# Self-attention over 128-row tiles: four of sixteen evacuations on ScalarE, register scales, split masked copies and spread statistics

**Trace summary.** How to read it: one execution, slowest core, us unless ns; L and a number is a source line. 1 busy time by engine, 2 the same in 40 slices (tenths; PEclk the granted TensorE clock), 3 DMA queues, 4 the chain that set the end, 5 groups by cost and what they waited for, 6 DMA issues and landing times.

```text
span 1452.0 us, 28740 instructions
## 1 busy us (share of the span) xinstructions
PE 1186.2 (82%) x10519; PEld 791.6 (55%) x10519; DVE 1005.8 (69%) x1631; ACT 820.7 (57%) x1576; POOL 606.3 (42%) x772
## 2 busy tenths in 40 slices
PE   5899999999899986777777767677756777699998
PEld 4666666666577653454555545455444444346665
DVE  3677788877322247999999999999959788622211
ACT  3566677766421247888888878888834444321110
POOL 1233243333100006888888888888723323200000
PEclk8999999999999998999999999999965555589999
DMA  8200001100000100000000000000000000000000
GB/s 222 97 1 2 2 16 59 46 1 1 1 1 0 58 1 1 2 0 0 0 0 0 1 1 0 0 0 0 0 1 1 1 1 1 0 0 15 15 14 15
DMA packets 17951, 20.93 MB, mean 14 GB/s; under 512 B 2067, under 2 KB 16341, under 8 KB 17621
## 3 DMA queue, kind: packets, MB, share of 16 engines
q1 hardware_dynamic: 17877, 19.88, 4.4%
HBM read 15.68 MB, written 4.19 MB: 14 GB/s over the span
## 4 chain that ended last, share of the span: by engine, by line
PE 54%; DVE 19%; issue 14%; ACT 7%; POOL 3%; POOLq 3%; DVEq 1%; DMA 0%; ACTq 0%
PE TP L546 9%; DVE nmx L1364 8%; PE MP L643 8%; PE SP L794 8%; PE MP L557 5%; PE MP L574 4%; PE SP L664 4%; PE SP L713 4%; PE MP L504 3%; PE SP L524 3%; POOLq L388 2%; ACT ET L942 2%; POOL E L389 2%; DVE ET L1376 2%; PE SP L692 2%
## 5 line engine op out<-in xcount | busy, mean ns | idle before, releaser
L1364 DVE TENSOR_REDUCE nmx<-SP 128x1 f32<-128x1024 f32 x256 | 311.8, 1218 | 14.3 <-PE SP L713 13.7
L996 ACT ACTIVATE hT<-SP,nms,sim_scale 128x1024 f32<-128x1024 f32 x256 | 308.2, 1204 | 12.1
L389 POOL TENSOR_SCALAR E<-hT,rfac 128x1024 f16<-128x1024 f32 x256 | 286.4, 1119 | 43.5 <-issue 43.5
L713 PE MATMUL SP<-kq,ET 128*128 128x512 bf16 x512 | 167.9, 413 | 98.6 <-ACT hT L996 94.3
L723 PEld LDWEIGHTS TP<-ident,E 128*128 128x128 f16 x2048 | 141.7, 104 | 97.6 <-POOL E L389 58.3
L723 PE MATMUL TP<-ident,E 128*128 128x128 f16 x2048 | 170.7, 231 | 16.0 <-POOL E L389 15.2
L1376 DVE TENSOR_SCALAR ET<-TP 128x1024 bf16<-128x1024 f16 x256 | 173.8, 679 | 1.8 <-PE TP L723 1.6
L942 ACT ACTIVATE ET<-TP 77x512 f32<-77x512 f32 x192 | 108.6, 590 | 89.2 <-PE TP L546 89.2
L348 POOL TENSOR_TENSOR E<-E,rec 128x1232 f32<-128x1232 f32 x32 | 72.0, 2251 | 169.7 <-DVE rec L1155 102.2
L348 POOL TENSOR_TENSOR hT<-hT,rec 128x1232 f32<-128x1232 f32 x32 | 72.3, 2260 | 168.0 <-DVE rec L1155 110.6
L557 PE MATMUL MP<-ET,VC 77*32 77x128 f32 (+1 forms) x1792 | 101.1, 286 | 29.5 <-ACT ET L942 16.7
(11 more groups left out here) (199 smaller groups left out, 2122.0 us busy)
## 6 DMA issues: line engine op xcount, KB each, us to landing
X<-in_x SPq DMA_DIRECT2D x4, 512.0 KB, 7.6
big<-in_L_xattn_W SPq DMA_DIRECT2D x2, 1024.0 KB, 11.8
scratch<-AT SPq DMA_DIRECT2D x4, 512.0 KB, 2.8
A<-scratch SPq DMA_DIRECT2D x2, 1024.0 KB, 5.4
big<-in_L_xattn_ff_w SPq DMA_DIRECT2D x1, 2048.0 KB, 7.5
out<-X SPq DMA_DIRECT2D x4, 512.0 KB, 2.9
w_L_xattn_ff_w<-in_L_xattn_ff_w SPq DMA_DIRECT2D x1, 1024.0 KB, 8.9
hT<-in_L_xattn_Wk SPq DMA_DIRECT2D x3, 256.0 KB, 6.8
```

Of the source, the lines that this page charges most:

```text
L389: g.tensor_scalar(RN[:, i, :], EX[:, i, :], rfac[:, i:i + 1], HROUND, ALU.mult, ALU.add).then_inc(signal("sa_rn"), 1)
L713: mm = pe.matmul(SP[:, 2 * (h % 2) + c, :], QM[:, h, :], KT1[:, h // HH, b * S + c * 512:b * S + (c + 1) * 512], start=True, stop=True)
L996: s.activation(EX[:, h % SAB, :], SP[:, 2 * (h % 2):2 * (h % 2) + 2, :].rearrange("p a n -> p (a n)"), ACT.Exp, bias=nms[:, h % 2:h % 2 + ...
L1364: v.tensor_reduce(nmx[:, h % 2:h % 2 + 1], SP[:, 2 * (h % 2):2 * (h % 2) + 2, :].rearrange("p a n -> p (a n)"), AX, ALU.max, negate=True). ...
```

**Timings so far.**

| what | value |
|---|---|
| median time | 1452.7 us |
| profiled execution, its own time | 1453.98 us |
| its span | 1452.0 us |
| busy over the span: PE, DVE, ACT, POOL | 82%, 69%, 57%, 42% |
| 600 to 960 us, inside the self-attention: row maxima (L1364) in it | 182 |
| four 80 us windows from 640 to 960 us: DVE busy | 76.82, 77.06, 77.31, 77.38 us |
| the same windows: ACT busy | 64.16, 65.96, 64.69, 66.41 us |
| the same windows: PE busy | 58.11, 58.40, 57.53, 58.32 us |
| the same windows: POOL busy | 65.36, 66.54, 65.82, 66.79 us |
| the same windows: granted TensorE clock | 0.91, 0.94, 0.94, 0.96 |

**Reference program.**

```python
def _fq(x, delta, zp, n_bits):
    xi = _round_ste(x / delta) + zp
    xq = jnp.clip(xi, 0.0, 2.0 ** n_bits - 1.0)
    return (xq - zp) * delta

def _attn(x, ctx, wq, wk, wv, wo, bo, dq, dk, dv, dw):
    ...                                   # q, k, v: (b, H, n, DH) from x and ctx
    sim = jnp.einsum('bhid,bhjd->bhij', _fq(q, dq, 128.0, 8), _fq(k, dk, 128.0, 8)) * SCALE
    attn = jax.nn.softmax(sim, axis=-1)
    out = jnp.einsum('bhij,bhjd->bhid', _fq(attn, dw, 0.0, 8), _fq(v, dv, 128.0, 8))
    out = out.transpose(0, 2, 1, 3).reshape(b, n, D)
    return out @ wo + bo

h1 = _ln(x, ln1_g, ln1_b)
x = _attn(h1, h1, a1_wq, a1_wk, a1_wv, a1_wo, a1_bo, d_q1, d_k1, d_v1, d_w1) + x
h2 = _ln(x, ln2_g, ln2_b)                 # statistics of the new x
```

**Modification.** Heads with h % 8 in (3, 7), four of the sixteen, are evacuated by ScalarE in place of VectorE, after the exponential of head h+3: it writes relu(1279 - x), which is 255 minus the clipped value. TensorE makes up for it with eight more matmuls against a constant of -255 in the values of those heads, and the rows of the output weights that belong to them change sign once. The scale of L992 and L996 comes from a ScalarE register in place of a 128 x 1 tile. The masked copies are two one-input operations for each pair of heads in place of one two-input operation, and the tile loop of GpSimd is unrolled. The row statistics go to three successive steps, each waiting for the one before, with no drains.

```diff
+EVA = (3, 7)
...
+        def evacuations(h):
+            on_act = h % HH in EVA
+            own = [u for u in range(H) if (u % HH in EVA) == on_act]
+            return "sa_pta" if on_act else "sa_pt", own.index(h), len(own)
...
             def sa_mask(t, pair):
-                h, half = 2 * pair, 2 * pair // HH
-                g.tensor_tensor(QM[:, h:h + 2, :], QT1[:, half, bass.ds(t * P, P)].unsqueeze(1).broadcast_to((P, 2, P)),
-                                head_of16[:, h % HH:h % HH + 2].unsqueeze(2).broadcast_to((P, 2, P)), ALU.mult).then_inc(signal("sa_qm"), 1)
+                for h in (2 * pair, 2 * pair + 1):
+                    mm = g.tensor_scalar(QM[:, h, :], QT1[:, h // HH, t * P:(t + 1) * P], head_of[:, h % HH:h % HH + 1], 1.0, ALU.mult, ALU.mult)
+                mm.then_inc(signal("sa_qm"), 1)
...
-            with pool.Fori(1, T - 1) as t:
-                sa_tile(t, False)
-            sa_tile(T - 1, True)
+            for t in range(1, T):
+                sa_tile(t, t == T - 1)
...
+            def sa_evacuated(t, h):
+                if h < 0:
+                    t, h = t - 1, h + H
+                if isinstance(t, int) and t < 0:
+                    return
+                name, before, of = evacuations(h)
+                pe.wait_ge(signal(name), t * of + before + 1)
...
             def sa_transposes(t, h):
                 k = t * H + h
                 pe.wait_ge(signal("sa_rn"), k + 1)
-                if not (isinstance(t, int) and k < 2):
-                    pe.wait_ge(signal("sa_pt"), k - 1)
+                sa_evacuated(t, h - 2)
...
             def sa_values(b, t, h):
-                pe.wait_ge(signal("sa_pt"), t * H + h + 1)
+                sa_evacuated(t, h)
                 if h == 0:
                     pe.wait_ge(signal("sa_on"), t)
+                on_act = h % HH in EVA
                 for c in range(TB):
-                    mm = pe.matmul(MP[:, 0, h * HD:(h + 1) * HD], PT[:, h % 2, c * P:(c + 1) * P],
-                                   V1[:, b * TB + c, h * HD:(h + 1) * HD], start=c == 0, stop=c == TB - 1)
+                    v = V1[:, b * TB + c, h * HD:(h + 1) * HD]
+                    mm = pe.matmul(MP[:, 0, h * HD:(h + 1) * HD], PT[:, h % 2, c * P:(c + 1) * P], v, start=c == 0,
+                                   stop=c == TB - 1 and not on_act)
+                    if on_act:
+                        mm = pe.matmul(MP[:, 0, h * HD:(h + 1) * HD], neg255[:], v, start=False, stop=c == TB - 1)
                 mm.then_inc(signal("sa_pv"), 1)
...
+            sim_reg = act.alloc_register("sim_scale_bits")
+            act.reg_load(sim_reg, sim_scale[0:1, 0:1].bitcast(I32))
...
-                s.activation(nms[:, i:i + 1], nmx[:, i:i + 1], ACT.Copy, scale=sim_scale[:, 0:1]).then_inc(signal("sa_nms"), 1)
+                s.activation(nms[:, i:i + 1], nmx[:, i:i + 1], ACT.Copy, scale=sim_reg).then_inc(signal("sa_nms"), 1)
...
-                             bias=nms[:, h % 2:h % 2 + 1], scale=sim_scale[:, 0:1],
+                             bias=nms[:, i:i + 1], scale=sim_reg,
...
+            def sa_evacuate(t, h):
+                if h < 0:
+                    t, h = t - 1, h + H
+                if isinstance(t, int) and t < 0 or h % HH not in EVA:
+                    return
+                k = t * H + h
+                act.wait_ge(signal("sa_tp"), k + 1)
+                if not (isinstance(t, int) and k < 2):
+                    act.wait_ge(signal("sa_pv"), k - 1)
+                s.activation(PT[:, h % 2, :], TP16[h % 2], ACT.Relu, scale=-1.0, bias=cst1279[:]).then_inc(signal("sa_pta"), 1)
...
                     sa_exponentials(t, h)
+                    sa_evacuate(t, h - 3)
...
+            v.tensor_scalar(W["L3_xattn_a1_wo"][:], W["L3_xattn_a1_wo"][:], wo_sign[:], None, ALU.mult).then_inc(signal("wo_sign"), 1)
...
             def sa_evacuate(t, h):
                 k = t * H + h
+                if h % HH in EVA:
+                    return
...
-            def sa_statistics(t, i):
-                statistics(t, i, 1)
+            def sa_statistics(t, step):
+                if step == 0:
+                    v.bn_stats(bst[:, 0, :], row(X, t)).then_inc(signal("sa_bst"), 1)
+                elif step == 1:
+                    v.bn_aggr(mvt[:, 0, :], bst[:, 0, :]).then_inc(signal("sa_mvt"), 1)
+                else:
+                    v.tensor_copy(row(mv[1], t), mvt[:, 0, :]).then_inc(signal("mv1"), 1)
```

More of the change, by code:

```diff
@@ L95, in program @@
         parity = sb("parity", [P, 2])
+        wo_sign = sb("wo_sign", [P, 1])
+        neg255 = sb("neg255", [P, P], BF16)
+        cst1279 = sb("cst1279", [P, 1])
         cst = sb("cst", [P, T + 1])
@@ L325, in _ @@
             g.memset(ones16[:], 1.0).then_inc(signal("cst"), 1)
+            g.memset(neg255[:], -255.0).then_inc(signal("cst"), 1)
+            g.memset(cst1279[:], HROUND + 255.0).then_inc(signal("cst"), 1)
             g.memset(VC[:], 0.0).then_inc(signal("cst"), 1)
             g.memset(VC16[:], 0.0).then_inc(signal("cst"), 1)
-            pool.wait_ge(signal("cst"), 5)
+            pool.wait_ge(signal("cst"), 7)
             pool.wait_ge(signal("css"), B)
@@ L704, in _ @@
             pe.wait_ge(signal("a_q"), 6 * NCH)
+            pe.wait_ge(signal("wo_sign"), 1)
             def sa_scores(b, t, h):
@@ L820, in _ @@
                 s.activation(cnT[:, k, :], MP[:, 1, k * B * M:(k + 1) * B * M], ACT.Copy, scale=col("L0_xattn_g_c", k)).then_inc(signal("cT"), 1)
-            act.wait_ge(signal("cst"), 5)
+            act.wait_ge(signal("cst"), 7)
             def evacuate_keys(i):
@@ L987, in _ @@
             act_chunks(qkv_chunk)
+            act.wait_ge(signal("keep_r"), 1)
+            sim_reg = act.alloc_register("sim_scale_bits")
+            act.reg_load(sim_reg, sim_scale[0:1, 0:1].bitcast(I32))
             def sa_exponentials(t, h):
@@ L995, in sa_exponentials @@
                     act.wait_ge(signal("sa_rn"), k - SAB + 1)
-                s.activation(EX[:, h % SAB, :], SP[:, 2 * (h % 2):2 * (h % 2) + 2, :].rearrange("p a n -> p (a n)"), ACT.Exp,
-                             bias=nms[:, h % 2:h % 2 + 1], scale=sim_scale[:, 0:1],
+                s.activation(EX[:, h % SAB, :], SP[:, 2 * i:2 * i + 2, :].rearrange("p a n -> p (a n)"), ACT.Exp,
+                             bias=nms[:, i:i + 1], scale=sim_reg,
                              accum_out=rsum[:, h % SAB:h % SAB + 1]).then_inc(signal("sa_exp"), 1)
+            def sa_evacuate(t, h):
[8 more added lines that the diff above has]
+                s.activation(PT[:, h % 2, :], TP16[h % 2], ACT.Relu, scale=-1.0, bias=cst1279[:]).then_inc(signal("sa_pta"), 1)
             def sa_output(t):
@@ L1011, in _ @@
                 sa_exponentials(0, h)
+                sa_evacuate(0, h - 3)
             with act.Fori(1, T) as t:
@@ L1018, in _ @@
                     sa_exponentials(t, h)
+                    sa_evacuate(t, h - 3)
+            for h in range(H - 3, H):
+                sa_evacuate(T - 1, h)
             sa_output(T - 1)
@@ L1048, in _ @@
             link(v.tensor_copy(head_of16[:], head_of[:]))
+            link(v.tensor_copy(wo_sign[:], head_of[:, EVA[0]:EVA[0] + 1]))
+            for h in EVA[1:]:
+                link(v.tensor_tensor(wo_sign[:], wo_sign[:], head_of[:, h:h + 1], ALU.add))
+            link(v.tensor_scalar(wo_sign[:], wo_sign[:], -2.0, 1.0, ALU.mult, ALU.add))
             link(v.tensor_reduce(parity[:], head_of[:].rearrange("p (i e) -> p e i", e=2), AX, ALU.add))
@@ L1359, in _ @@
             dve_chunks(qkv_chunk)
+            dve.wait_ge(s_in["w3"], 16 * len(WEIGHTS[13:]))
+            v.tensor_scalar(W["L3_xattn_a1_wo"][:], W["L3_xattn_a1_wo"][:], wo_sign[:], None, ALU.mult).then_inc(signal("wo_sign"), 1)
             dve.wait_ge(signal("a_q"), 6 * NCH)
@@ L1381, in sa_residual @@
                 v.tensor_tensor(row(X, t), MP[:, 1, 0:D], row(X, t), ALU.add).then_inc(signal("sa_x"), 1)
-            def sa_statistics(t, i):
-                statistics(t, i, 1)
+            def sa_statistics(t, step):
[5 more added lines that the diff above has]
+                    v.tensor_copy(row(mv[1], t), mvt[:, 0, :]).then_inc(signal("mv1"), 1)
             def sa_tile(t, first):
                 for h in range(H):
+                    if h > 12 and not first:
+                        dve.wait_ge(signal(("sa_x", "sa_bst", "sa_mvt")[h - 13]), t)
                     sa_max(t, h)
@@ L1399, in sa_tile @@
                             sa_residual(t - 1)
-                        if h == 14:
-                            sa_statistics(t - 1, 0)
+                        if h > 12:
+                            sa_statistics(t - 1, h - 13)
             sa_tile(0, True)
@@ L1410, in _ @@
             sa_residual(T - 1)
-            sa_statistics(T - 1, 0)
+            for step in range(3):
+                dve.wait_ge(signal(("sa_x", "sa_bst", "sa_mvt")[step]), T)
+                sa_statistics(T - 1, step)
```

**Effect.** Run time went up by 5.3%.

The changed kernel takes 1531.08 us (median; 1530.48 to 1532.58) against 1453.9 us before it on the same chip: a ratio of 1.053, 95% interval 1.0512 to 1.0549, 77 us slower. Its profiled span is 1529.8 us. The 256 row maxima of the self-attention start within 582.1 us (555.1 to 1137.2); before, within 506.3 us (553.3 to 1059.6). So 75.8 us of it arise inside this stage.

What follows compares the result with a forecast made beforehand. The prediction took the ring through the two score buffers as the bound: four heads at 9.0 us against 7.9 measured, 64 x (9.0 - 7.9) = 70 us more, so 1522 us, range 1480 to 1550 us.

Steps and rivals of the forecast that it cites:

- the ring through the two score buffers: Self-attention stage: scores, maximum, scaled maximum and exponential on each score buffer, claimed to bound the stage at 3.67 us for two heads.
- VectorE's relief: VectorE loses four evacuations a tile, but the ring was said not to contain them.
- The 1.8 us of delay: Scores of head h+2 wait behind ScalarE's evacuation: 0.25 us start, 1.11 us evacuation, about 0.65 us for sixteen matmuls.
- the once-a-tile work: Work done once per tile in the self-attention stage, adding 0.2 us to the 8.8 us for four heads.
- the sum of 9.0 us for four heads: Even heads' buffer: 3.49 + 1.8 + 3.49 = 8.8 us, with once-a-tile work 9.0, against 7.9 measured before.
- The rival of a hidden wait: TensorE's wait hidden, only ScalarE's throughput counts: 7.7 us for four heads, about 1440 us; faster by over 0.2% given 0.07.
- The register scale: Scale without a tile in L992 and L996: saves 88 ns in each, ring falls to about 3.49 us.
- "Cheaper masked copies" and statistics beside the ring: The cheaper masked copies and the spread statistics were said to lie beside the ring of the self-attention stage.

**Why the prediction was right.**

**The main cause.** The forecast was 1522 us (1480 to 1550), slower, because ScalarE's evacuation would enter the ring through the two score buffers by way of TensorE's program order. The ring is the chain of scores, maximum, scaled maximum and exponential, which must end before the next scores may overwrite the buffer; a round of it serves two heads. It measured 1531.1 us against 1453.9, and this is what happened: TensorE's queue holds the values of head h-3, which wait for the evacuation, ahead of the scores of head h+2, whose buffer is already free. With the values issued one step later and nothing else changed, the kernel took 1459.5 us, so 71.6 of the 77 us come back by reordering TensorE's queue alone, the clock's share included. With all evacuations on VectorE and the rest of the change kept it took 1446.0 us, and with the evacuations alone on the kernel before 1531.8 us. Of the 1.23 us by which four heads got longer, 1.05 us lie in the round that holds the evacuation.

**The ring as the bound: right for the changed kernel, not shown for the kernel before.** A round was to take 3.67 us before and 3.49 us with the register. With the clock held by extra matmuls three of the four rounds without an evacuation take 3.58 to 3.60 us; in the changed kernel they take 3.72 to 4.27 us. VectorE's relief bought nothing, as foreseen: its busy share fell from 77 to 62 us in 80 while the stage grew by 75.8 us. In the kernel before, though, VectorE was busy for 77 of 80 us, and with all evacuations on VectorE the shorter ring and the rest of the change gained 8.6 us, where the ring alone would give 64 x 0.36 = 23 us; VectorE was again busy for 77 us. So VectorE's queue may have been the bound there as much as the ring.

**The 1.8 us of delay: too much, and the other round too little.** The sum had 0.25 us of start, 1.11 us of evacuation and 0.65 us for sixteen matmuls. In the trace the evacuation starts as the exponential ends (782.32), takes 1.11 us, and the sixteen values take 0.42 us up to the scores (783.48 to 783.90), since they follow each other at about 25 ns. The scores start 1.58 us after the exponential in place of 0.23 us, a delay of 1.35 us. In 35 of 59 rounds that is nearly all of it; in the other 24 there is more, as where the scores then took 1.01 us in place of 0.60 us. On average a round with an evacuation took 5.04 us, 1.55 us above the 3.49 us. The round without one was to take 3.49 us, with 0.2 us for the once-a-tile work, and took 4.14 us: 4.67 us into head 14, where VectorE's addition and statistics set the pace, and 4.27 us into head 10, behind the projection. That the sum of 9.0 us for four heads came near the measured 9.18 us is in part luck.

**The clock: left out of the sum.** After the wait of 1.95 us TensorE ran slower: the granted clock is 0.56 from 783.4 to 787 us, so most of that stretch is at 1.2 GHz, and the windows in the stage fell from 0.91 to 0.96 before to 0.77 to 0.85. Twelve useless matmuls inside each wait brought 0.96 to 1.00 and 1507.2 us, so about 24 us of the 77 go with the clock. The Trainium skill ("TensorE: Matmul & The Clock Gate", section "What's actually happening") says that the throttled state is the default and that activity releases it; the extra matmuls agree with it. Of the 1.52 us by which a tile is shorter with the extra matmuls, 0.69 us lie in the step to head 10, behind the projection, which took 1.91 us in 10 of 15 tiles and 1.02 to 1.03 us in all of them with the extra matmuls. A tile took 36.71 us, 9.18 us for four heads, against 31.81 / 4 = 7.95 us before, and 64 x 1.23 = 78 us. With the clock held four heads took 35.19 / 4 = 8.80 us, less than the 9.0 us forecast: the forecast came within 9 us of the measured time because the part without the clock was put too high.

**The rival of a hidden wait: right that it would not come, wrong in its size.** The forecast said that with TensorE's wait hidden the kernel would take about 1440 us. With the values one step later that wait is off the ring, and it took 1459.5 us, with 31.99 / 4 = 8.0 us for four heads where the forecast had 7.7 us. That is 12 us above the 1447.3 us for the same order with all evacuations on VectorE, about a sixth of the loss. The evacuation still delays the exponential behind it, 2.33 us to the next one in place of about 1.8 us, but the step after that is shorter, 1.33 to 1.71 us, so where the 12 us arise is not shown.

**The register scale: the right size, the wrong worth.** Each operation lost about 90 ns (1204 to 1115, 294 to 202), as the two shapes read before promised (1311 to 1223). The Trainium skill ("ScalarE: Activation LUTs", section "What ACT_TABLE_LOAD costs") gives about 93 ns for each such operand, and this trace agrees. But 64 x 0.36 = 23 us of gain did not appear beside the evacuations: the kernel with the evacuations alone, and the old scale, takes 1531.8 us, the same as the whole change. With the register the rounds with an evacuation are 0.17 us shorter (5.21 to 5.04 us), as foreseen; but the rounds without one into heads 2, 6 and 10 gained nothing (11.87 us in sum with the old scale, 11.88 with the register), and the one into head 14, where the spread statistics now stand, grew from 3.94 to 4.67 us. No run moved the statistics alone.

**"Cheaper masked copies" and statistics beside the ring: wrong.** A pair went from 0.61 to 0.75 us. With all evacuations on VectorE, GpSimd is busy for 69 of 80 us, and that kernel still gains 8.6 us, so the copies do not set the end. The spread statistics do not lie beside the ring: the round into head 14, in which VectorE goes from maximum to maximum almost without a pause, took 4.67 us in place of 3.91 us before. With all evacuations on VectorE the steps to heads 13, 14 and 15 still sum to 6.76 us in place of 7.00; beside the evacuations they sum to 7.00 us as before.

**What to carry to other kernels.**

Before work moves from a full engine to one with room, look at who consumes its result and what stands behind that consumer in its in-order queue: here values that nobody needed yet held up scores that everybody needed. Where a result comes later than before, move its consumer later too, which here gave back 72 of 77 us, and then ask whether the move still pays: here the kernel was still 12 us slower than with the work left where it was. A new wait on TensorE is priced with its clock: read the granted clock in the stretch behind the wait, not only the wait.

**What the runs showed of the hardware that was not expected.**

- Useless matmuls made the kernel faster: twelve of 128 x 256 inside each wait took it from 1531.1 to 1507.2 us, with the granted clock in the stage from 0.77 to 0.85 up to 0.96 to 1.00. A wait of 1.9 us among otherwise busy TensorE work, once in about 9 us, came with the slower clock.
- With all evacuations on VectorE the clock in the two windows shown is 1.00, where the kernel before had 0.91 and 0.94 in them, though TensorE is busy for 55 us of 80 in place of 58.
- A one-input copy of 128 x 128 with a scale per partition takes 375 ns on GpSimd, while a two-input one of twice the size takes 612 ns: halving the size and dropping an input did not halve the time.
- Sixteen 16-column matmuls with a weight load each passed in 0.42 us, at the same distance of about 25 ns whether or not the weights alternate between two tiles.
